# Attention: one copy of each softmax row sum inverted in a 32-column tile, the inverses repeated through a table in DRAM

### What is the reference?

```python
def _L0_xattn_ref(x, y, Wq, Wk, Wv, Wp, bp):
    q = _split_heads(x @ Wq)
    k = _split_heads(y @ Wk)
    v = _split_heads(y @ Wv)
    attn = jnp.einsum('bhid,bhjd->bhij', q, k) * SCALE
    attn = jax.nn.softmax(attn, axis=-1)
    out = jnp.einsum('bhij,bhjd->bhid', attn, v)
    ...
    return out @ Wp + bp

x = x + _L0_xattn_ref(_layernorm(x, axis=-1), ctx_1024, ...)
x = x + _L0_ffn_ref(_layernorm(x, axis=-1), ...)
```

### Which lines change?

The DMA of row sums now takes every 32nd partition only, one copy for each head: 4 partitions of 1024 numbers, spread as 128 partitions of 32 (`sums`). One reciprocal of 32 columns makes `inverse`. A DMA stores it in a table in DRAM, and two DMAs read the table back, repeating each head's row for its 16 partitions, into RR. The multiplication on GpSimd is unchanged but waits for these loads.

```diff
-    OC, RC, RR = (sb(n, [P, KD, S], FP32) for n in ("OC", "RC", "RR"))
+    OC, RR = (sb(n, [P, KD, S], FP32) for n in ("OC", "RR"))
+    sums, inverse = (sb(n, [P, H * S // P], FP32) for n in ("sums", "inverse"))
...
-                    hold(rr_ready, KD * b)
-                    sp.dma_start(RC[:, :, :].rearrange("p g q -> p (g q)"), PVS[1:P:2, :, :]).then_inc(rc_moved, 16)
+                    hold(rr_ready, b)
+                    sp.dma_start(sums[:, :], PVS[1:P:2 * DH, :, :]).then_inc(rc_moved, 16)
+
+            def store_inverse():
+                b, u, j, live = batch(i, c, 0)
+                if live:
+                    hold(rr_ready, b + 1)
+                    hold(rr_loaded, 32 * (b - 1))
+                    sp.dma_start(sums_table[u, :, :, :].rearrange("c f (x w) -> (c f x) w", w=H * S // P), inverse[:, :]).then_inc(inverse_stored[u], 16)
+
+            def load_inverse():
+                b, u, j, live = batch(i, c, 0)
+                if live:
+                    hold(inverse_stored[u], 16 * (j + 1))
+                    hold(oT_ready, b)
+                    for f in range(2):
+                        sp.dma_start(RR[f:P:2, :, :].rearrange("p g q -> p (g q)"),
+                                     sums_table[u, :, f, :].rearrange("c (o w) -> c o w", o=1).to_broadcast([4, DH, 2 * S])) \
+                            .then_inc(rr_loaded, 16)
...
             rows()
+            store_inverse()
             queries(2, QH, qh_ready)
             queries(0, QH, qh_ready)
             queries(1, QL, ql_ready)
             attended()
+            load_inverse()
...
-                    pool.wait_ge(rr_ready, KD * (b + 1))
+                    pool.wait_ge(rr_loaded, 32 * (b + 1))
                     pool.wait_ge(oc_moved, 16 * (b + 1))
...
-            def row_sums(g):
+            def row_sums():
                 b, u, j, live = batch(i, c, 0)
                 if live:
-                    if g == 0:
-                        dve.wait_ge(rc_moved, 16 * (b + 1))
-                        wait(dve, oT_ready, b)
-                    dve.reciprocal(RR[:, g, :], RC[:, g, :]).then_inc(rr_ready, 1)
+                    dve.wait_ge(rc_moved, 16 * (b + 1))
+                    before = batch(i, c, 1)
+                    if before[3]:
+                        dve.wait_ge(inverse_stored[before[1]], 16 * (before[2] + 1))
+                    dve.reciprocal(inverse[:, :], sums[:, :]).then_inc(rr_ready, 1)
...
             residual()
-            row_sums(0)
+            row_sums()
             low_queries()
-            row_sums(1)
             rows()
...
+    sums_table = nc.dram_tensor("sums_table", [2, 4, 2, 2 * S], FP32, kind="Internal").ap()
```

More of the change, by code:

```diff
@@ L42, with attention_phase @@
 FE = 2
-def attention_phase(nc, ctx, sem, bank, ident, L, search_consts, x, ctxT, wq, wk, wv, wp, bp, nw, rw, rb, out, xn_table):
+def attention_phase(nc, ctx, sem, bank, ident, L, search_consts, x, ctxT, wq, wk, wv, wp, bp, nw, rw, rb, out, xn_table, sums_table):
     def sb(name, shape, dt):
@@ L109, in attention_phase @@
     oc_moved, rc_moved = sem("oc_moved"), sem("rc_moved")
+    inverse_stored = [sem(f"inverse_stored{u}") for u in range(2)]
+    rr_loaded = sem("rr_loaded")
     pool_const, dve_const, search_const = sem("pool_const"), sem("dve_const"), sem("search_const")
@@ L1583, in program @@
         with ExitStack() as phase:
-            attention_phase(nc, phase, sem, bank, ident, L, search_consts, x, ctxT, wq, wk, wv, wp, bp, nw, rw, rb, out, xn_table)
+            attention_phase(nc, phase, sem, bank, ident, L, search_consts, x, ctxT, wq, wk, wv, wp, bp, nw, rw, rb, out, xn_table, sums_table)
         with ExitStack() as phase:
```

### What did one profiled run look like?

One profiled execution on the slowest core, in us unless ns is written; L12 is line 12 of the kernel. 1 busy time (PEld: TensorE's weight loads), 2 busy tenths in 40 slices (PEclk: granted clock), 3 DMA queues, 4 the chain that ended last, 5 costly groups with the idle time before them and its releaser, 6 DMA issues. The chain is left out here.

```text
span 1070.6 us, 20274 instructions
## 1 busy us (share of the span) xinstructions
PE 881.9 (82%) x6015; PEld 699.6 (65%) x6015; DVE 789.9 (74%) x1688; ACT 501.8 (47%) x887; POOL 602.8 (56%) x565
## 2 busy tenths in 40 slices
PE   3899999999999999998610015899999999999994
PEld 2566766667766676665400014689988888889994
DVE  4668887888888888886279976777777777767652
ACT  1445555655565555654230002555555555655531
POOL 3246655665656565665470035678666676766535
PEclk9889999999999999998655556899999999999998
DMA  4444555556555555554251003255555455655523
GB/s 155 143 141 170 214 204 195 195 189 224 181 203 185 212 202 195 195 191 148 89 169 40 0 14 103 83 155 160 147 147 142 142 152 142 176 155 163 149 65 39
DMA packets 109940, 159.92 MB, mean 149 GB/s; under 512 B 19260, under 2 KB 76860, under 8 KB 109776
## 3 DMA queue, kind: packets, MB, share of 16 engines
q1 hardware_dynamic: 94288, 133.78, 36.0%
q0 software_dynamic: 15616, 25.70, 10.7%
HBM read 66.55 MB, written 26.28 MB: 87 GB/s over the span
## 5 line engine op out<-in xcount | busy, mean ns | idle before, releaser
L526 DVE TENSOR_REDUCE NM<-bank 128x4 f32<-128x480 f32 x256 | 159.7, 656 | 54.2 <-PE bank L636 53.6
L369 ACT ACTIVATE PT<-bank 120x512 f32<-120x512 f32 x256 | 139.0, 595 | 67.2 <-PE bank L661 66.5
L311 POOL TENSOR_SCALAR XN<-X,mv,rstd 128x256 f32<-128x256 f32 x128 | 155.3, 1221 | 6.9 <-POOL rstd L306 6.1
L1477 PE MATMUL bank<-W2H,HH 128*128 128x256 f32 x512 | 146.1, 285 | 0.0
L1478 PE MATMUL bank<-W2L,HH 128*128 128x256 f32 x512 | 144.6, 282 | 0.0
L1479 PE MATMUL bank<-W2H,HL 128*128 128x256 f32 x512 | 144.6, 282 | 0.0
L971 POOL DMA_INDIRECT out_dram<-C,IO x60 | 109.3, 1822 | 51.1 <-issue 30.5
L1233 DVE TENSOR_TENSOR HL<-hf,HH 128x512 fp32r<-128x512 f32 x128 | 86.7, 692 | 41.1 <-ACT HH L1388 41.0
L636 PEld LDWEIGHTS bank<-KX,QX 128*128 128x128 f32 x512 | 72.2, 193 | 62.1 <-issue 29.4
L479 DVE RECIPROCAL RR<-RC 128x256 f32<-128x256 f32 x64 | 111.2, 1741 | 1.4 <-DMA RC<-PVS 1.4
L636 PE MATMUL bank<-KX,QX 128*128 128x240 f32 x512 | 103.3, 315 | 10.4 <-issue 4.9
(11 more groups left out here) (174 smaller groups left out, 1782.5 us busy)
## 6 DMA issues: line engine op xcount, KB each, us to landing
QX<-QH SPq DMA_DIRECT2D x64, 256.0 KB
W<-w1T_dram SPq DMA_DIRECT2D x16, 1024.0 KB, 9.5
W<-w2T_dram SPq DMA_DIRECT2D x16, 1024.0 KB, 6.0
KX<-KH SPq DMA_DIRECT2D x64, 240.0 KB, 2.3
X<-x_dram SPq DMA_DIRECT2D x32, 256.0 KB, 2.7
QX<-QL SPq DMA_DIRECT2D x32, 256.0 KB
RC<-PVS SPq DMA_DIRECT2D x32, 256.0 KB, 2.4
OC<-PVS SPq DMA_DIRECT2D x32, 256.0 KB, 2.6
```

The costliest lines, as they stand in the source:

```text
L311: ins = pool.tensor_scalar(dst[:, t, :], src[:, t, :], mv[:, t, 0:1], rstd[:, t:t + 1], ALU.subtract, ALU.mult)
L369: act.activation(PT[u][0:M, HE * k:HE * (k + 1), :], score_bank[k % 2][0:M, :], ACT.Exp, scale=SCALE) \
L526: dve.tensor_reduce(NM[u][:, t, :].rearrange("p (f n e) -> p n e f", n=HN, e=HE)[:, n, :, :], smax_bank[q % 2][:, 0:4 * M].rearrange("p (e ...
L1477: pe.matmul(o, wh, xh, start=first, stop=False)
```

### How fast was the old version?

| | |
|---|---|
| median of 3 runs | 1072.49 us (1067.3 to 1077.46) |
| the profiled execution | 1072.27 us, span 1070.6 us |
| TensorE busy over the span | 881.9 us (82%) |
| VectorE | 789.9 us (74%) |
| ScalarE | 501.8 us (47%) |
| GpSimd | 602.8 us (56%) |
| reciprocals, RR<-RC | 111.2 us, 64 of 1741 ns |
| granted TensorE clock, 100 to 460 us | 1.00 |

### What was expected?

The prediction took TensorE to set the pace in the attention loop. From 1072.5 us it added 1.5 for the steps and 2 for the drain and took off 2 for earlier queries: 1074 us, between 1062 and 1087.

### Did it help?

Slower: a run takes 1.1% more time than it did.

| | median | range |
|---|---|---|
| before | 1070.64 us | 1066.89 to 1077.46, 10 runs |
| after | 1082.17 us | 1078.48 to 1088.57, 10 runs |

The ratio is 1.0111 with a 95% interval of 1.0081 to 1.0140: the change costs 11.5 us.

A forecast was written before the change was run, and what follows sets the result against it.

The forecast's parts named there:

- TensorE sets the pace: In the attention loop TensorE is busy 14.45 of 15.03 us a step; VectorE loses 3.2 us, none on TensorE's path.
- The gain of 1 or 2 us: In the loop, an earlier low_queries, whose copy into QX is issued behind two others, may return 1 or 2 us.
- The margin of 0.6 us of the query copies absorbs the shift: On the SyncE queue the store delays the last QX copy about 0.5 us; the margin absorbs it, 0.05 us a step allowed.
- The strongest way to slower: Margin missing: queries arrive 0.5 us late in each of 32 steps, 16 us, giving 1088 us; over 1% slower had 0.24.
- RR comes in time in the loop: GpSimd needs RR only some 5 us after the OC copy's issue, so the added store and load cost nothing there.
- The drain pays about 2 us once: At the attention stage's end, the inverses' way, longer by a store and a load, costs about 2 us once.
- the likeliest case: For the whole kernel, a time within 1% of before, given a chance of 0.61.
- its term for the step: In the attention loop, 0.05 us a step allowed for the later query copies, 1.5 us over 32 steps.

### Why was the prediction wrong on the size of the loss, and right on what bounds the kernel?

The main cause of the 11.5 us (1.0111, interval 1.0081 to 1.0140) is the longer way of the inverses on the SyncE queue: its store stands ahead of the copies of the next queries, and its repeated loads land late. Each part was taken away: without the store the ratio is 1.0037 (1.0008 to 1.0066), with loads from 64 different rows of DRAM in place of four repeated ones it is 1.0050 (1.0021 to 1.0079), and with neither the store nor the four groups (one row repeated for 64 partitions) it is 0.9994 (0.9963 to 1.0026). The two parts overlap: 0.7% and 0.6% add up to more than the 1.1%, since without the store the multiplication starts 11.3 us into a step in place of 12.3, and the late RR no longer reaches TensorE in the loop. In the traces the step of 15.04 us grew to 15.33: with the different rows it is 15.19, so of the 7.4 us of the loop 3.6 go with the late RR and 3.8 with the queries, if RR is mended first.

**TensorE sets the pace, and in the loop VectorE's relief is worth nothing that can be measured: right.** The prediction held that the reciprocals stand off TensorE's path. VectorE was busy for 88 us less after. Cut to 16 columns each in the kernel before, with nothing else changed, the reciprocals gave 1067.98 us beside 1068.65 us, a ratio of 0.9992 (0.9965 to 1.0019), and a step of 15.00 us beside 15.04. The gain of 1 or 2 us that the forecast took off, for earlier copies of the queries' low part, lies inside that interval: it is neither shown nor excluded. What the trace of that kernel has is a drain that is 2.1 us shorter (33.23 us beside 35.37), which is another place than the forecast named.

**The margin of 0.6 us of the query copies absorbs the shift: this step failed.** The prediction had found the store ahead of the three copies into QX and its half microsecond. It took the end of the busy slices of the DMA engines (267.6 us), less the copy into OC, for the time at which the queries are there, 266.9 us, and so put 0.05 us on a step. The real room was smaller. In steps where TensorE does wait for the last copy it starts 2.45 us behind that copy's issue (2.44 us in the kernel before with the store added). In the step of the kernel before that the prediction read, this gives 264.69 + 2.45 = 267.14 us, and the maxima started at 267.47: an estimated room of 0.33 us, not 0.6. In 3 steps from 100 to 460 us TensorE already waited. With a store of 16 KB added to the kernel before at that place, the last copy went out 0.58 us later behind the X load, the step went from 15.04 to 15.23 us, and the time rose to 1.0051 (1.0023 to 1.0078), 5.5 us; TensorE waited 21 times, 6.4 us in all. The same store behind the copies cost nothing that can be measured, 0.9996 (0.9973 to 1.0019). The strongest way to slower in the prediction was this mechanism, with 0.5 us a step; the mechanism was right, and its price of 0.19 us lay between.

**RR comes in time in the loop: this step failed too.** The prediction gave the loads back no time of their own. It gave GpSimd some 5 us from the issue of the copy into OC. In the step looked at OC was issued at 253.72 us and GpSimd was free at 257.97, but the two loads, issued from 254.46 to 255.66 us, released it only at 260.21, 4.5 us behind the end of the second issue. In the slices between, one to four tenths of the DMA engines were busy, at 83 GB/s in the mean and then 54. GpSimd waited for RR 24 times, 40.6 us in all, and in 8 of the steps from 100 to 460 us that went on into the weights of TensorE's projection; those eight took 15.51 to 15.71 us, and the other steps from 156 to 478 us mostly 15.15 to 15.25. With 64 different rows the waits of GpSimd fell to one, the step from 15.33 to 15.19 us, and 6.5 us of the loss were gone. At the end of the drain, where the same transfers follow on the queue each time, GpSimd was released 4.5 us behind the end of the issue with the four groups (4.9 us without the store), 2.2 us with 64 different rows and 2.3 us with one row repeated 64 times: the form of the load costs, and not the repetition.

The transfer names four rows, each repeated 16 times. The Trainium skill, "DMA: Bandwidth & Descriptors", section "Why a DMA increments its semaphore by 16 and not by 1", says that such a DMA is spread over as many engines, at most 16, as divide the slowest dimension of both sides; for the four groups here that would be 4 of 16. The trace agrees in part: a quarter of the 350 to 410 GB/s of the other transfers is 88 to 103 GB/s, and the load moved 51 to 113 GB/s in its first 2 us. The fall to about 54 GB/s in its second half is not explained by that, and no run was made on it. The same page's "Rules for kernel authors" asks for an outermost dimension that is a multiple of 16; one row repeated 64 times, which has it, moved 123 to 236 GB/s in its main part and its last bytes by 3.6 us after the first issue.

**The drain pays about 2 us once: the size came out, but not from its parts.** From the last query matmuls to the last product of GpSimd it took 35.37 us before and 37.21 us after, 1.8 us more. The prediction counted only the longer way. From the last reciprocal to the last product it took 0.1 us before and 7.1 us after, 7.0 us more. Against that the reciprocals themselves, which the prediction had put off TensorE's path, stood on it here: 3.33 us before, 0.32 after. And they began 29.8 us behind the last query matmuls in place of 32.0. So the 2 us are in part luck. Before:

```profile
517.45 3.33 DVE L479 RECIPROCAL RR<-RC 128x256 f32<-128x256 f32 x2
...
520.86 1.26 POOL L321 TENSOR_TENSOR OT<-OC,RR 128x512 f32<-128x512 f32 x1 [2.15 <-DVE RR L479]
```

After:

```profile
522.61 0.32 DVE L502 RECIPROCAL inverse<-sums 128x32 f32<-128x32 f32 x1
522.96 0.33 SPq L215 DMA_DIRECT2D sums_table<-inverse  x1
...
524.39 1.10 SPq L223 DMA_DIRECT2D RR<-sums_table  x2
...
530.03 1.26 POOL L343 TENSOR_TENSOR OT<-OC,RR 128x512 f32<-128x512 f32 x1 [6.15 <-DMA RR<-sums_table]
```

With 64 different rows in place of the four groups the drain was 33.9 us, shorter than before; so here the relief of VectorE is worth something, and the form of the load took it back. The drains have to be compared with care, as each is one trace and TensorE's granted clock differs: its mean is 0.78 before, 0.86 after and 0.93 with the 64 rows. The last but one projection of the drain took 3.78 us before (granted clock 0.50, the 1.2 GHz level), 2.73 us after (0.72) and 1.99 us with the 64 rows (1.00, the 2.4 GHz level). Before:

```profile
511.83:515.61 3.78, 3.78 (x14) 3.06 (x10) 0.00 (x0) 0.60 (x1) 0.00 (x0) 0.50 0.47 168
```

After:

```profile
518.05:520.78 2.73, 2.73 (x15) 2.33 (x11) 0.00 (x0) 0.60 (x1) 2.36 (x2) 0.72 0.16 48
```

Ahead of it TensorE had been busy for 9.1 of the 10 us from 490 us on at 1.00 before, and for 8.6 of the 10 us from 500 us on at 1.00 after. About 1 us of the earlier start of the last reciprocal after is thus clock and not the change.

**The forecast time.** 1074 us was some 8 us short of the measured 1082.17 us, inside the range of 1062 to 1087 us; the likeliest case, no difference beyond 1%, missed narrowly, with an interval that reaches down to 1.0081. The sum was short in its term for the step, 1.5 us for the loop where the traces have 7.4 us (25 steps of 0.30 us).

**What stays open.** The loop and the drain show 9.2 us, and the medians differ by 11.5. The two profiled executions differ by only 5.7 us in their spans (1076.3 and 1070.6): behind the attention stage, from the first matmul of the routed stage on, the one before took 529.5 us and the one after 526.1. That part has the same code in all these kernels and took between 523.6 and 530.5 us in single profiled executions, so the missing 2.3 us can't be placed with one trace of each. Stretches of lower clock ahead of the steady part add to this: in the traces with the 64 different rows and with the one row, a single early step took 19.8 and 19.2 us, at granted clocks of 0.74 and 0.82. How much of the loss the early store causes through RR, and how much through the queries alone, is told only roughly: the store alone cost 5.5 us, its removal brought about 8. The kernel after with its own store moved behind the copies of the queries was not run; it would send the loads of RR out no earlier.

### What carries over to other kernels?

Before an engine is relieved, read in the timeline whether it ends any wait of the engine that sets the pace: here the reciprocals did not in the loop, and cutting them there left the time at 0.9992 (0.9965 to 1.0019). A small DMA in a fixed queue costs its issue, 0.55 us here, to everything behind it, so where nothing needs it earlier it belongs behind the transfer that the pacing engine waits for; the margin of that transfer is read from the waits that already occur and from the time between issue and release in a step that does wait (2.45 us here), not from when the DMA engines fall idle. A load that repeats a few rows has to be looked at in the DMA slices: few busy tenths with nothing else under way are a sign that its form is slow, and a run with another form of the same size tells whether it is.

### What was not expected of the hardware?

- 256 KB in two loads of 4 rows repeated 16 times released their reader 4.5 us after the issue was over, mostly at 50 to 110 GB/s; with one row repeated 64 times the last bytes moved about 2.4 us behind the issue, and with 64 different rows or one repeated the reader was released 2.2 and 2.3 us behind it in the drain.
- The reciprocal of 32 columns took 0.35 us and that of 256 columns 1.74 us. An eighth of the columns is a fifth of the time; as an estimate from these two, 0.15 us of each is fixed and a column costs 6.2 ns. That gives 0.25 us for 16 columns, which took 0.247 us.
- One store of 128 pieces of 128 bytes, at a place where nobody waits behind it, was free within the interval: 0.9996 (0.9973 to 1.0019).
